# Expert stage: half products between pairs of gather fills, W1 in 512-byte pieces, one buffer of one-hots, blocks unrolled

## The diff under test

The `up` product of a quarter, before one run of 64 matmuls after four fills, is cut in two halves of 32, one after each pair of fills, with a semaphore for each half. The ReLUs of a block, before 8 in a row between the first and second quarter of the next block, come two at a time after each fill of its second quarter. W1 is held as [set, t, f] instead of [t, set, f], so that it is read in pieces of 512 instead of 128 bytes; it has two buffers, and a part is loaded a whole part ahead, in 8 transfers instead of 4. `pick` and `hidden` have one buffer instead of two. The loop over parts is written out.

```diff
--- before.py
+++ after.py
@@ -1028,7 +1028,7 @@
     TURN = max(n for n in range(1, 9) if TT % n == 0)
     TURNS = TT // TURN
     EARLY = 6 * TT // 7
-    w1_v = a["L0_ffn_W1"].rearrange("g s (p t) f -> p t (g s) f", t=DT)
+    w1_v = a["L0_ffn_W1"].rearrange("g s (p t) f -> p (g s) (t f)", t=DT)
     GB = 32
     permT_all, tok, hid = carried.permT_all, carried.tok, carried.hid
     hid_kept, hidden_out = carried.hid_kept, carried.hidden_out
@@ -1041,36 +1041,30 @@
 
         sb = shelf(nc, carried.rest)
         perm = sb("perm", [P, TT, ES], F16)
-        pick = [sb(f"pick{n}", [P, HT, EB, GP], F16) for n in range(2)]
+        pick = sb("pick", [P, HT, EB, GP], F16)
         chosen = [sb(f"chosen{n}", [P, EB, HN]) for n in range(2)]
-        w1 = sb("w1", [P, DT, EB, F])
-        hidden = [sb(f"hidden{n}", [P, JB, HN]) for n in range(2)]
+        w1 = [sb(f"w1_{n}", [P, EB, DT, F]) for n in range(2)]
+        hidden = sb("hidden", [P, JB, HN])
         b1 = sb("b1", [P, NJ])
         ident = sb("ident16", [P, P], F16)
         pieces, pairs = sb("pieces", [P, 4], F16), sb("pieces_of_halves", [P, GP], F16)
         ps = es.enter_context(nc.psum_tensor("ps_up", [P, 8, BANK], F32))
 
-        w1_in = [sem(f"w1_in{t}") for t in range(DT)]
+        w1_in = [sem(f"w1_in{n}") for n in range(2)]
         b1_in = sem("b1_in")
         choices_out = sem("choices_out")
         masks = sem("masks_made")
         ident_made = sem("ident16_made")
         perm_turned, perm_copied = sem("perm_turned"), [sem("perm_copied_by_act"), sem("perm_copied_by_dve")]
         pick_made = sem("pick_made")
-        gathered, up_done = [sem(f"gathered_by_rows{r}") for r in range(R)], sem("up_done")
+        gathered, up_done = [sem(f"gathered_by_rows{r}") for r in range(R)], [sem(f"up_done{n}") for n in range(2)]
         moved = [sem("chosen_by_act"), sem("chosen_by_dve")]
         hidden_made = sem("hidden_made")
 
-        def blocks(eng, one):
-
-            one(0, 0, 0)
-            one(1, 0, 1)
-            with eng.Fori(1, PARTS) as m:
-                one(2 * m, m, 0)
-                one(2 * m + 1, m, 1)
-
-        def first(k, upto=0):
-            return isinstance(k, int) and k <= upto
+        def blocks(one):
+
+            for k in range(BLKS):
+                one(k, k // 2, k % 2)
 
         def share(f, eng):
             return (f + 1) // 2 if eng == 0 else f // 2
@@ -1082,11 +1076,12 @@
         with nc.Block() as block:
             @block.sync
             def _(sp):
-                def load_w1(e, t):
-                    sp.dma_start(w1[:, t, :, :], w1_v[:, t, bass.ds(e * EB, EB), :]).then_inc(w1_in[t], 16)
-
-                for t in range(DT):
-                    load_w1(0, t)
+                def load_w1(e, j):
+                    sp.dma_start(w1[e % 2][:, 4 * j:4 * j + 4, :, :].rearrange("p e t f -> p e (t f)"),
+                                 w1_v[:, e * EB + 4 * j:e * EB + 4 * j + 4, :]).then_inc(w1_in[e % 2], 16)
+
+                for j in range(JB):
+                    load_w1(0, j)
                 with nc.allow_non_contiguous_dma(reason="b1 as columns"):
                     b1_v = a["L0_ffn_b1"].rearrange("g s f -> s f g")
                     for s in range(4):
@@ -1094,14 +1089,13 @@
                 sp.dma_start(scratch["choices"], permT_all[:, :]).then_inc(choices_out, 16)
 
                 def one(k, e, half):
-                    if half == 0 and not first(k):
-                        for t in range(DT):
-                            sp.wait_ge(up_done, ev(k - 1, DT, t))
-                            load_w1(e, t)
-                        store(k - 1, e - 1, 1)
-                    if half == 1:
-                        store(k - 1, e, 0)
-                    if first(k, 1) and k == 1:
+                    if k > 0:
+                        store(k - 1)
+                    if half == 0 and e + 1 < PARTS:
+
+                        for j in range(JB):
+                            load_w1(e + 1, j)
+                    if k == 1:
                         first_of_the_next_stage()
 
                 def first_of_the_next_stage():
@@ -1113,18 +1107,19 @@
                     for i in range(3):
                         load_x2(sp, 0, 0, i)
 
-                def store(k, e, half):
+                def store(k):
+                    e, half = k // 2, k % 2
                     sp.wait_ge(hidden_made, ev(k, JB, JB - 1))
-                    sp.dma_start(scratch["hidden"][bass.ds(e * JB, JB), :, half * HN:(half + 1) * HN].rearrange("j p n -> p j n"),
-                                 hidden[half][:, :, :]).then_inc(hidden_out[half], 16)
-
-                blocks(sp, one)
+                    sp.dma_start(scratch["hidden"][e * JB:(e + 1) * JB, :, half * HN:(half + 1) * HN].rearrange("j p n -> p j n"),
+                                 hidden[:, :, :]).then_inc(hidden_out[half], 16)
+
+                blocks(one)
 
                 for q, t in ((0, 0), (1, 1)):
                     for r in range(R):
                         sp.wait_ge(gathered[r], ev(BLKS - 1, PER, (t + 1) * FILLS - 1))
                     load_w2(sp, q)
-                store(BLKS - 1, PARTS - 1, 1)
+                store(BLKS - 1)
 
             @block.gpsimd
             def _(pool):
@@ -1140,18 +1135,18 @@
                 def one(k, e, half):
                     for f in range(FILLS):
                         t0 = half * HT + f * FT
-                        if first(k, 1):
+                        if k < 2:
                             turns = (t0 + FT - 1) // TURN + 1
                             for n in range(2):
                                 if share(turns, n):
                                     pool.wait_ge(perm_copied[n], share(turns, n))
-                        else:
+                        if k > 0:
                             for r in range(R):
-                                pool.wait_ge(gathered[r], ev(k - 2, PER, (DT - 1) * FILLS + f))
-                        pool.tensor_tensor(pick[half][:, f * FT:(f + 1) * FT, :, :],
-                                           perm[:, t0:t0 + FT, bass.ds(e * EB, EB)].unsqueeze(3).broadcast_to([P, FT, EB, GP]),
+                                pool.wait_ge(gathered[r], ev(k - 1, PER, (DT - 1) * FILLS + f))
+                        pool.tensor_tensor(pick[:, f * FT:(f + 1) * FT, :, :],
+                                           perm[:, t0:t0 + FT, e * EB:(e + 1) * EB].unsqueeze(3).broadcast_to([P, FT, EB, GP]),
                                            pairs[:, :].unsqueeze(1).unsqueeze(1).broadcast_to([P, FT, EB, GP]), ALU.mult).then_inc(pick_made, 1)
-                    if first(k, 1) and k == 1:
+                    if k == 1:
                         pool.wait_ge(choices_out, 16)
                         pool.wait_ge(perm_turned, TURNS)
                     if half == 1:
@@ -1160,17 +1155,17 @@
                 def keep(k, e):
 
                     pool.wait_ge(hidden_made, ev(k, JB, JB - 1))
-                    pool.tensor_copy(hid[:, bass.ds(e * JB, JB), :], hidden[0][:, :, 0:GB]).then_inc(hid_kept, 1)
-
-                blocks(pool, one)
-
-            def evacuate(eng, r, k, parts):
-                for t in parts:
+                    pool.tensor_copy(hid[:, e * JB:(e + 1) * JB, :], hidden[:, :, 0:GB]).then_inc(hid_kept, 1)
+
+                blocks(one)
+
+            def evacuate(eng, r, k, t, between=None):
                     for f in range(FILLS):
                         n = t * FILLS + f
-                        if f == 0 and not (first(k) and t < 2):
-
-                            eng.wait_ge(up_done, ev(k, DT, t - 2) if t >= 2 else ev(k - 1, DT, t + 2))
+                        if f == 0 and DT * k + t >= 2:
+
+                            for u in up_done:
+                                eng.wait_ge(u, DT * k + t - 1)
                         eng.wait_ge(gathered[r], ev(k, PER, n))
                         to = chosen[t % 2][:, :, f * FT * R * GP:(f + 1) * FT * R * GP]
                         dst = to.rearrange("p e (t r g) -> p r t e g", r=R, g=GP)[:, r]
@@ -1179,6 +1174,8 @@
                             eng.activation(dst, src, ACT.Copy, scale=1.0 / UP).then_inc(moved[0], 1)
                         else:
                             eng.tensor_scalar(dst, src, 1.0 / UP, None, ALU.mult).then_inc(moved[1], 1)
+                        if between:
+                            between(f)
 
             def turned_choices(f):
 
@@ -1193,25 +1190,27 @@
                     act.activation(dst, src, ACT.Copy).then_inc(perm_copied[0], 1)
 
                 def one(k, e, half):
-                    evacuate(act, 0, k, range(1))
-                    if not first(k):
-                        relu(k - 1, e if half else e - 1, 1 - half)
-                    evacuate(act, 0, k, range(1, DT))
-
-                def relu(k, e, half):
-                    act.wait_ge(up_done, ev(k, DT, DT - 1))
-                    if first(k):
```

(97 more changed lines are left out.)

## The computation

```python
perm = (logits == jnp.max(logits, axis=-3, keepdims=True)).astype(x.dtype)
permuted = jnp.einsum('bntd,bntes->bnesd', grouped, perm)
inner = jax.nn.relu(jnp.einsum('bnesd,esdf->bnesf', permuted, W1) + b1)
result_permuted = jnp.einsum('bnesf,esdf->bnesd', inner, W2) + b2
result = jnp.einsum('bnesd,bntes->bntd', result_permuted, perm)
```

## Where the time went without the edit

| | value |
|---|---|
| time, median of 3 runs | 1755.28 us (1752.54 to 1757.54) |
| profiled execution, its time | 1749.38 us |
| its span | 1747.3 us |
| TensorE matmul busy | 1613.9 us (92%) |
| mean granted TensorE clock | 0.971 |
| first gather matmul to last start of an up matmul | 1291.5 to 1491.8 us |
| granted clock in 1300:1330, 1330:1360, ... 1450:1480 us | 0.89, 0.89, 0.94, 0.89, 0.80, 0.92 |
| copy out of PSUM, median: VectorE, ScalarE | 625 ns, 556 ns |
| ReLU, median of one of 8 in a block | 368 ns |
| one-hots of a fill on GpSimd, mean | 934 ns |

### Its profile

One profiled execution on the slowest core, in us unless ns is written; L12 is line 12 of the kernel. 1 busy time (PEld: TensorE's weight loads), 2 busy tenths in 40 slices (PEclk: granted clock), 3 DMA queues, 4 the chain that ended last, 5 costly groups with the idle time before them and its releaser, 6 DMA issues. The chain is left out here.

```text
span 1747.3 us, 47009 instructions
## 1 busy us (share of the span) xinstructions
PE 1613.9 (92%) x18720; PEld 1418.7 (81%) x18720; DVE 1240.7 (71%) x2059; ACT 741.9 (42%) x1383; POOL 460.5 (26%) x528
## 2 busy tenths in 40 slices
PE   8799999999999999999999999999857767699898
PEld 6798899999899999899999899999746666566665
DVE  5588777788878788878788877788434333777676
ACT  3344334444434444434443434443234344455553
POOL 1322432232432232332232342232121110211120
PEclk9899999999999999999999999999969898899999
DMA  7344545444555444554544554443985234955554
GB/s 210 82 125 116 143 131 137 141 121 112 140 133 138 136 128 112 137 134 130 143 130 112 134 137 131 139 133 103 267 204 103 52 73 94 172 165 147 147 154 140
DMA packets 341192, 235.20 MB, mean 135 GB/s; under 512 B 114832, under 2 KB 285072, under 8 KB 340944
## 3 DMA queue, kind: packets, MB, share of 16 engines
q1 hardware_dynamic: 341072, 233.37, 51.6%
HBM read 183.79 MB, written 49.55 MB: 134 GB/s over the span
## 5 line engine op out<-in xcount | busy, mean ns | idle before, releaser
L588 POOL TENSOR_TENSOR ctxL<-ctx_raw,ctxH 125x512 fp32r<-125x512 f32 x192 | 253.1, 1353 | 7.9 <-ACT ctxH L673 7.9
L604 ACT ACTIVATE probs<-ps,exp_shift 128x750 f32<-128x750 f32 x64 | 56.8, 888 | 416.9 <-DVE exp_shift L706 416.9
L836 PE MATMUL ps<-probsTL,ctxH 125*128 125x224 f32 x768 | 215.9, 281 | 0.3 <-DVE probsTL L714 0.3
L838 PE MATMUL ps<-probsTH,ctxH 125*128 125x224 f32 x768 | 211.4, 275 | 0.0
L837 PE MATMUL ps<-probsTH,ctxL 125*128 125x224 f32 x768 | 209.8, 273 | 0.0
L581 POOL TENSOR_TENSOR x<-x,out_bias_row 128x512 f32<-128x512 f32 x64 | 81.3, 1293 | 481.0 <-DMA x<-in_x 473.3
L836 PE MATMUL ps<-ctxTL,atH 128*96 128x376 f32 (+1 forms) x512 | 173.7, 339 | 6.3 <-DVE x L747 6.3
L837 PE MATMUL ps<-ctxTH,atL 128*96 128x376 f32 (+1 forms) x512 | 172.7, 337 | 0.0
L838 PE MATMUL ps<-ctxTH,atH 128*96 128x376 f32 (+1 forms) x512 | 172.3, 336 | 0.0
L1465 ACT ACTIVATE stage<-ps_down 128x512 f32<-128x512 f32 x224 | 121.4, 640 | 102.5 <-PE ps_down L1553 102.5
L1181 DVE TENSOR_SCALAR chosen<-ps_up 128x448 f32<-128x448 f32 x128 | 75.7, 622 | 119.0 <-PE ps_up L1259 118.3
(11 more groups left out here) (144 smaller groups left out, 3907.2 us busy)
## 6 DMA issues: line engine op xcount, KB each, us to landing
ctx_blocks<-in_ctx SPq DMA_DIRECT2D x128, 375.0 KB, 6.5
ctx_raw<-in_ctx SPq DMA_DIRECT2D x32, 1500.0 KB
x_pairs<-x_scratch SPq DMA_DIRECT2D x56, 256.0 KB, 3.9
out<-x_pairs SPq DMA_DIRECT2D x56, 256.0 KB, 2.4
tok<-halves_scratch SPq DMA_DIRECT2D x4, 3072.0 KB, 19.7
xn<-in_x SPq DMA_DIRECT2D x32, 256.0 KB, 3.2
x<-in_x SPq DMA_DIRECT2D x32, 256.0 KB, 5.5
x_scratch<-x SPq DMA_DIRECT2D x32, 256.0 KB, 3.2
```

Source lines behind the costliest of these rows:

```text
L588: pool.tensor_tensor(ctxL[:, c, :], ctx_raw[:, c, :], ctxH[:, c, :].bitcast(F32), ALU.subtract).then_inc(ctx_low, 1)
L604: act.activation(probs[0:n, q, :].rearrange("p (a b) -> p a b", b=KH), score_view(q), ACT.Exp, bias=shift[0:n, q, 1:2], scale=SCALE, accum ...
L836: pe.matmul(out, lh, rl, start=first, stop=False)
L838: return pe.matmul(out, lh, rh, start=False, stop=last)
```

## Timing with the edit

Faster: a run takes 0.88% less time than it did.

The changed kernel takes 1739.87 us (median, 1737.85 to 1742.06), against 1755.64 us before: a ratio of 0.9912, 95% interval 0.989 to 0.9934, or 15.8 us less. The forecast was 1742 us, 1729 to 1753.

A forecast was written before the change was run, and what follows sets the result against it. The prediction took TensorE to bound the first-layer stage. Its gains, 5.5 us for copy waits, 2 for ReLUs, 6 for the loop and 1 for W1's pieces, less 1.5 for W1's wait, gave about 13 us: 1742 us, range 1729 to 1753.

The forecast's parts named there:

- TensorE's own work as the bound: Stage of the experts' first layer, about 202 us: TensorE bounds it, with a clean step of about 4.2 us.
- the supply of instructions: TensorE's 24 us of issue stops before gathers look like a supply with its own period; hidden waits return as longer gaps.
- The waits for copies: After each pair of fills TensorE waits for copies out of PSUM, 11.3 us on VectorE and 9.9 us on ScalarE.
- the VectorE part: Waits for VectorE's copies, 11.3 us: half a product of 0.87 us covers a 0.63 us copy, so nearly all could go.
- the ScalarE part: Waits for ScalarE's copies, 9.9 us: most belongs to the eight ReLUs of a block; 2 us of it goes.
- the 5.5 us of the sum: Gain from hiding copy waits behind half products, with half of the 11 us given back to the supply of instructions.
- The loop: Loop over parts: written out, it saves two stops of 3.8 us at the jump back, 6 us less.
- The ReLUs: Eight ReLUs a block, 3 us, spread over four fills: 2 us of the waits on ScalarE goes.
- W1: Loads of W1: longer pieces ease the queues by perhaps 1 us; waiting for a whole part counts 1.5 us against.
- the wait for a whole part: The first product waits for all 2 MB of its W1 part instead of a quarter: 1 to 2 us against.
- The clock: Danger: more, shorter stops hold TensorE's clock low; ten more products at 3.2 us, with W1's wait, 1762 us; slower 0.09.

## Looking back

### Why the prediction came close, and where its steps were off

The stage in the profiled executions, from first gather to last product (us; the clock is the granted one):

| kernel | stage | matmul busy | waits for copies | "issue" | clock | ratio of the times |
|---|---|---|---|---|---|---|
| before | 200.6 | 142.3 | 21.2 | 36.9 | 0.89 | 1 |
| loop written out alone | 196.7 | 138.6 | 19.7 | 38.3 | 0.92 | 0.9977 |
| product in halves alone | 197.3 | 140.2 | 4.0 | 53.1 | 0.91 | 0.9995 |
| both | 188.6 | 135.0 | 3.8 | 49.7 | 0.95 | 0.9909 |
| full change without the halves | 195.6 | 140.2 | 15.5 | 39.1 | 0.92 | 0.9954 |
| full change | 188.0 | 134.9 | 3.1 | 50.0 | 0.94 | 0.9912 |
| full change, once more | 183.7 | 132.7 | 2.8 | 48.0 | 0.96 | 0.9904 |

The last two rows are one kernel: from one profiled execution to another the stage differed by 4.3 us. Differences of this size between rows are within what a single trace can show; the ratios rest on several executions each.

**The main cause.** The kernel became 15.8 us faster (0.9912, 0.989 to 0.9934) because the product is cut in halves between pairs of fills and the loop is written out, both together: with these two parts alone it took 0.9909 (0.9892 to 0.9926) of the time before, beside 0.9904 for the full change on the same chip. The loop written out alone gave 0.9977 (0.9962 to 0.9993), the halves alone nothing that can be measured (0.9995, 0.9982 to 1.0009).

The forecast was 1742 us (1729 to 1753), 13 us less; measured were 1739.87 us. The direction held and the time lay in the range, but not the way there; that the sum came so near is in part luck, as errors in it cancelled.

**What bounds the stage.** The prediction took TensorE's own work as the bound and the supply of instructions as a side effect. By the traces the supply is the bound in most of the stage. In the changed kernel TensorE stands for issue 39 times, each time 126 matmuls (now and then 125 or 127) or twice as many after the last, from 0.2 to 4.8 us and at the median 0.96 us. A typical stretch from stop to stop takes 3.8 us, of which the matmuls fill 2.6 to 3.0. Five times two stretches pass with no stop between; there the matmuls ran at the lower clock or TensorE had waited for a copy, which fits a supply that catches up meanwhile. With half of the columns in each product matmul (half of the groups left out of it), the same instructions had 24 us less work at full clock, and the time stayed where it was (0.9903 against 0.9912 of the time before; 3.92 us between the same two stops instead of 3.91). Half of these 24 us became idle time, 11.8 us, and most of the rest went to a lower clock. The transfers of instructions show the same step. In 30 us of the changed kernel, 1426 to 1456 us, the queue for instructions moved (kind: packets, MB, share of 16 engines):

```profile
q8 instruction: 8, 0.13, 1.9%
```

8 packets of about 16 KB in 30 us are one in 3.75 us, the distance of the stops; with half of the columns it is 8 in 30 us too. 1.9% of 16 engines' 30 us is 9.1 us, 1.1 us a packet, so the transfer itself is not what fills the 3.75 us; what else does wasn't tried. That the stops are waits for these packets is read from the equal counts and distances; no record names it as their cause. The Trainium skill, "Runtime: NRT & Kernel Launch", section "Instruction fetch mechanics", says that engines take in their instructions in blocks of 16 KiB or 256 instructions, by a queue of their own. The trace agrees on the size: 126 matmuls with their 126 weight loads are 252 instructions, and the few waits between them make up the rest. The same section of the Trainium skill calls the crossing into the next block mostly hidden; here it showed as a stop of 0.96 us at the median, and the measurement decides.

**The waits for copies** were named rightly: 21.2 us before, 3.1 us after. The prediction took the VectorE part of 11 us as hidden and gave half of it back, and of the ScalarE part, 9.9 us, it let only 2 us go. Of that part 8.1 us went, and 7.2 us with the halves alone and the ReLUs still in a row. In the traces 18.1 us were hidden and 13.1 us came back as stops for issue, nearly three quarters; with the halves alone it was 16.2 of 17.2 us, and nothing was won. Taken out of the full change, the halves cost 0.9954 against 0.9912, about 7 us: near the 5.5 us of the sum, but only beside the written-out loop. Put on the written-out loop with nothing else, they brought more, from 0.9977 to 0.9909, about 12 us. Why the two prices differ isn't shown; the kernel without the halves has the spread ReLUs and the second buffer of W1, which may stand in for a part of them.

**The loop** was priced at 6 us for its two stops of 3.8 us. By itself it is worth about 4 us (0.9977, and 3.9 us of the stage). The Trainium skill, "Runtime: NRT & Kernel Launch", section "Instruction fetch mechanics", says that a taken jump out of the blocks at hand breaks the fetching ahead. The trace agrees: 3.79 and 3.89 us of standing at the two jumps back; with only the loop written out, the stops around these places were 1.5 us at the most. The prediction treated the two gains as independent terms of a sum. That step failed: their ratios alone multiply to 0.9972, and together they measured 0.9909.

**The ReLUs** were given 2 us. With all eight in a row again the full change took 0.9917 (0.9896 to 0.9939), the same, and TensorE waited 0.3 us for ScalarE's copies. The halves had already hidden these waits. Without the halves the spread ReLUs may be worth something: the full change with whole products waited 0.7 us for ScalarE, the written-out loop alone 8.3 us.

**W1** was given 1 us for longer pieces and 1.5 us against for the wait for a whole part. The 1 us was a guess without a measured row behind it. With pieces of 128 bytes again the time was 0.9911 (0.9892 to 0.993), the same. The first product waited for nothing: it began 5.1 us behind the first gather (1289.7 to 1294.8), against 6.4 us before. In its second half TensorE stood 4.80 us for issue, while the data queue took 102% of the 16 DMA engines' time (1296 to 1303 us, `choices` going out and the second part of W1 coming in); in the kernel before, the longest stop at this place was 3.71 us. The changed kernel's stop, in its timeline, and the data queue in 1296 to 1303 us:

```profile
1302.21 0.96 PE L1279 MATMUL ps_up<-chosen,w 128*32 128x112 f32 x12 [4.80 <-issue]
q1 hardware_dynamic: 1832, 2.22, 102.4%
```

**The clock** had no term in the sum. The prediction named it only as a danger, with more short stops holding it low and the time at 1762 us; its own terms, ten products at 1.46 us more and the wait for W1, give only about 1757 us. The clock went the other way. By busy time it is the larger part of the stage's gain: 7.4 of 12.6 us are less matmul time for the same matmuls, at a granted clock of 0.94 instead of 0.89. That is a mean of stretches at 2.4 GHz and at 1.2 GHz. Stretches at the lower level often stand behind stops: with the halves alone, a half product took 1.72 instead of 0.97 us behind the jump back of 3.72 us. Not every stop has one behind it: in the changed kernel the half product behind a stop of 2.28 us took 0.97 us (start, length, instructions, idle before):

```profile
1420.35 0.47 PE L1257 MATMUL ps_up<-pick,tok 64*128 64x64 f16 x20 [2.28 <-issue]
1420.74 0.97 PE L1279 MATMUL ps_up<-chosen,w 128*32 128x112 f32 x32
```

The Trainium skill, "TensorE: Matmul & The Clock Gate", section "HAM oscillation — how this bites in real kernels", says that idle gaps bring the clock down and that the work behind them is slow; the trace agrees in the first of these two places and not in the second. How much of the 7.4 us shortened the stage isn't shown: with half of the columns the clock was 0.85, and the stage took 186.8 us, between the 183.7 and 188.0 us of the full change's two traces.

**How the sum still came out.** Loop 4 instead of 6, ReLUs 0 instead of 2, W1 0 instead of -0.5, and the halves about 7 instead of 5.5 us, if taken out of the full change. These add up to 11 us; the rest of the 15.8 us lies in the pair, which is worth more than its parts.

**What stays open.** Why the two parts give more together than apart: 8 us by the medians, 11 us by the ratios. The traces show 4.8 us of it, little more than two traces of one kernel differ: the stage got shorter by 12.0 us with both, by 3.9 and 3.3 us with each, and the difference lies 3.2 us in idle time (58.3 us before, 58.1 and 57.1 alone, 53.7 with both) and 1.5 us in matmul time. A plain reading is that a stretch gets shorter only when it has neither a wait, nor a jump, nor a slow spell behind a jump; that is argued, not shown. For the rest, the traces of the kernel before and of the halves alone are of executions about 6 us quicker than their medians, and none of typical ones was at hand. Nor was it tried why the stage behind took 3.1 us longer in the profile after; in the other kernels it varied between 255.6 and 258.4 us.

### What to carry to other kernels

When idle time "for issue" returns after an equal number of instructions, measure the distance from stop to stop before pricing a hidden wait: time hidden inside such a stretch comes back at its end. Write out loops around long runs of small matmuls together with the hiding of waits, and don't add up their gains as if they were independent. Fewer and larger matmuls would ask less of the supply; that wasn't tried here. A kernel with the same instructions and less work in each tells in one run whether the engine's work or its supply sets the pace; read its granted clock too, which fell from 0.94 to 0.85 here.

### What the runs showed of the hardware that was not expected

In the changed kernel pairs of weight load and matmul follow each other 16 ns (gathers) or 28 ns (products) apart at full clock, yet 126 of them took mostly 3.4 to 4.2 us while little else moved. With half of the columns, products 17 to 19 ns apart, they took mostly 3.3 to 4.2 us. That is 26 to 33 ns for a pair.

When much data was coming in, the same stretch was longer in the changed kernel, and the stop at its end with it. It took up to 5.1 us with a part of W1 coming in. With W2 coming in it took 6.5 us, 2.6 of them matmuls, while the data queue took 120% of the 16 DMA engines' time. At the first products, with the choices going out and W1 coming in, it took 7.8 us. That the transfers are the cause was not tried by itself.

The jump back of a loop cost 3.7 to 3.9 us of standing, twice in each of the two kernels that had one.
